# A four-layer gated transformer stack: value quarters made in place, joined loads on two queues, and small steps moved off VectorE

**Trace summary.** How to read it: one execution, slowest core, us unless ns; L and a number is a source line. 1 busy time by engine, 2 the same in 40 slices (tenths; PEclk the granted TensorE clock), 3 DMA queues, 4 the chain that set the end, 5 groups by cost and what they waited for, 6 DMA issues and landing times.

```text
span 245.6 us, 5608 instructions; the slowest of 8 cores (231.7 to 245.6 us)
## 1 busy us (share of the span) xinstructions
PE 199.3 (81%) x2094; PEld 139.8 (57%) x2094; DVE 182.2 (74%) x563; ACT 131.3 (53%) x279; POOL 87.5 (36%) x162
## 2 busy tenths in 40 slices
PE   0098798875898999965899997898758599799994
PEld 0096577332477997524788885545534357475343
DVE  0746758899865676998667789778997557984874
ACT  2017753573465646844464643255876537684383
POOL 7455152557687310577813123204230010000100
PEclk9999759999799999999799999558999869999999
DMA  4999960010120000012000016100218400000001
GB/s 78 284 298 302 275 212 3 1 21 13 26 34 3 3 0 0 3 42 43 0 5 4 1 59 148 59 1 0 68 40 159 81 0 3 1 3 3 0 3 43
DMA packets 18728, 14.25 MB, mean 58 GB/s; under 512 B 12227, under 2 KB 16010, under 8 KB 18573
## 3 DMA queue, kind: packets, MB, share of 16 engines
q1 hardware_dynamic: 18701, 13.89, 21.8%
HBM read 12.44 MB, written 0.27 MB: 52 GB/s over the span
## 4 chain that ended last, share of the span: by engine, by line
PE 49%; DVE 30%; issue 5%; ACT 5%; DMA 5%; SPq 4%; DVEq 0%; POOL 0%
PE ps_all L1488 7%; PE ps_all L1470 4%; PE ps_all L1630 4%; DVE wide_b L1220 3%; DVE den L1206 3%; PE ps_all L1535 3%; PE ps_all L1523 3%; PE ps_all L1592 3%; PE ps_all L1480 2%; DMA ctx_t<-in_ctx_t 2%; PE ps_all L1612 2%; DMA v_pad<-in_v 2%; PE ps_all L1821 2%; DVE den L1210 2%; PE ps_all L1772 2%
## 5 line engine op out<-in xcount | busy, mean ns | idle before, releaser
L608 POOL TENSOR_TENSOR rstd<-rstd,minus_half 128x1 f32<-128x1 f32 x40 | 22.0, 554 | 64.1 <-DVE rstd L1130 64.0
L1152 DVE TENSOR_REDUCE mx<-ps_all 128x8 f32<-128x512 f32 (+1 forms) x24 | 20.7, 866 | 15.4 <-PE ps_all L1592 5.9
L1470 PE MATMUL ps_all<-still 128*128 128x256 bf16 x136 | 24.0, 288 | 8.3 <-POOLq L621 2.8
L608 POOL TENSOR_TENSOR wide_a<-wide_a,wide_b 128x512 f32<-128x512 f32 x16 | 21.9, 1388 | 17.0 <-DVE wide_b L1220 16.9
L847 ACT COPY wide_a<-ps_all 128x512 f32<-128x512 f32 (+1 forms) x24 | 17.3, 726 | 17.4 <-PE ps_all L1488 11.2
L1470 PEld LDWEIGHTS ps_all<-still 128*128 128x128 bf16 x136 | 12.8, 103 | 19.2 <-issue 4.0
L1488 PE MATMUL ps_all<-ident,wide_b 128*128 128x128 f32 x128 | 19.8, 288 | 0.7 <-ACT wide_b L861 0.3
L847 ACT COPY wide_c<-ps_all 128x128 f32<-128x128 f32 (+2 forms) x24 | 11.8, 495 | 11.0 <-PE ps_all L1790 4.9
L1562 PE MATMUL ps_all<-w_qkv,qt 128*128 128x512 f32 x32 | 15.3, 601 | 1.9 <-ACT qt L869 1.9
L861 ACT ACTIVATE wide_b<-wide_b 128x512 f32<-128x512 f32 (+1 forms) x20 | 14.2, 716 | 4.2 <-DVE wide_b L1155 4.2
L1155 DVE TENSOR_TENSOR wide_b<-ps_all,mx 128x512 f32<-128x512 f32 (+1 forms) x20 | 15.8, 792 | 0.4
(11 more groups left out here) (244 smaller groups left out, 525.5 us busy)
## 6 DMA issues: line engine op xcount, KB each, us to landing
w_qkv<-in_w_qkv SPq DMA_DIRECT2D x2, 768.0 KB, 9.0
w<-in_w SPq DMA_DIRECT2D x3, 384.0 KB, 9.6
raw<-in_tern SPq DMA_DIRECT2D x1, 1024.0 KB, 13.3
wide_c<-wide_c SPq DMA_DIRECT2D x16, 64.0 KB, 2.1
wide_a<-in_k SPq DMA_DIRECT2D x4, 256.0 KB, 2.9
wide_a<-in_k SPq DMA_DIRECT2D x8, 128.0 KB, 4.8
v_pad<-in_v SPq DMA_DIRECT2D x8, 128.0 KB, 5.1
conv_rep<-in_conv_w SPq DMA_DIRECT2D x1, 768.0 KB, 5.2
```

Source lines behind the costliest of these rows:

```text
L608: return gp.tensor_tensor(o, a, b, op)
L1152: v.tensor_reduce(most, of, AX.X, ALU.max).then_inc(*done(f"{n}_max"))
L1470: mm(ps_all[:, bank, 0:STILL], still[:, 0:P], still[:], start=True, stop=True)
```

**Starting point.**

| | before |
|---|---|
| time, median of 3 runs | 244.37 us (243.2 to 245.71) |
| span of the profiled execution, slowest core | 245.6 us |
| spans of the other cores | from 231.7 us |
| TensorE busy | 199.3 us, 81% |
| VectorE busy | 182.2 us, 74% |
| ScalarE busy | 131.3 us, 53% |
| GpSimd busy | 87.5 us, 36% |
| chain that ended last | PE 49%, DVE 30%, issue 5%, ACT 5%, DMA 5%, SPq 4% |

**Reference program.**

```python
def xattn0(src, tgt, src_mask, tgt_mask, W_src, W_tgt, W_out):   # 8 heads of 16
    key, val = split((src @ W_src.T + b_src) * src_mask, 2)
    q = (tgt @ W_tgt.T + b_tgt) * tgt_mask
    attn = softmax(where(src_mask == 0, -inf, q @ key.T / 4))
    return concat([tgt, attn @ val]) @ W_out.T + b_out

def layer(x, ...):                                   # twice, 8 heads of 64
    h = shift_token(x)
    q, k, v = split(h @ wqkv, 3)
    q = q / clip(norm(q), 1e-12) * qs                # k likewise
    q, k = rotary_xpos(q, k)
    x = x + local_attention(q, k, v) @ wo
    h = shift_token(x)
    h = (h - mean) / sqrt(var + 1e-05) * lg + lb
    a, g = split(h @ w1 + b1, 2)
    return x + (a * gelu(g)) @ w2 + b2
```

**Patch.**

- Values: TensorE writes each quarter (batch by parity of head) straight into the half of the partitions where it is read, with the columns of the weights rearranged on the host; the copies by DMA are gone, and the mask has a second column for the swapped rows.
- Loads: inputs are joined into fewer transfers (`head`, `source`, `mask_rows`); `source` and `w_first` are issued by ScalarE's queue, the rest by SyncE. Keys and values of the third and fourth block get buffers of their own and are loaded earlier; biases go to DRAM and back after five of the other loads instead of after all.
- Epsilon: a constant third group of statistics with variance epsilon and no elements of weight in the mean is aggregated with the others, so the addition is gone.
- Floor: a Relu and a bias of the logarithm on ScalarE in place of a maximum on VectorE.
- Gated biases: added as rows by small bf16 products on TensorE; gelu and gating are one instruction each over 384 columns instead of three over 128.
- `ORDER`, `BANK_TABLE` and `WARM_TABLE` are new throughout.

```diff
@@ value quarters, first block and layers (TensorE)
-                for c in range(2):
-                    mm(ps("l0a_kv", 0, D), ctx_t[:, e, c, :], w_src[:, c, D:2 * D], start=(c == 0), stop=False)
...
+                for slot in range(2):
+                    for c in range(2):
+                        for half in range(2):
+                            b = slot ^ half
+                            mm(ps("l0a_kv", 64 * slot, 64)[64 * half:64 * half + 64, :], ctx_t[:, e, c, 64 * b:64 * b + 64],
+                               w_src[:, c, D + 64 * half:D + 64 * half + 64], start=(c == 0), stop=False)
...
-                    m = mm(ps(f"{n}_v"), hs, w_qkv[:, L, 2 * INNER:3 * INNER], start=True, stop=True)
+                    for slot in range(2):
+                        for half in range(2):
+                            b = slot ^ half
+                            m = mm(ps(f"{n}_v", 256 * slot, 256)[64 * half:64 * half + 64, :], hs[:, 64 * b:64 * b + 64],
+                                   w_qkv[:, L, 2 * INNER + 256 * half:2 * INNER + 256 * half + 256], start=True, stop=True)
...
-                    pe.wait_ge(signal(f"{n}_dup{s}"), 32)
@@ gated biases (TensorE, ScalarE, VectorE)
+                            at = BIAS_AT["up"] + ((2 * L + half) * FFC + c) * P
+                            mm(ps(f"{n}_hid", half * BANK + c * P, P), rows[:, at:at + P], row_sel[:], start=True, stop=False)
                             m = mm(ps(f"{n}_hid", half * BANK + c * P, P), w_1[:, L, half, c, :], ht[:, s, :],
-                                   start=True, stop=True)
+                                   start=False, stop=True)
...
-                    for c in range(FFC):
-                        n_op = a.activation(wide_b[:, s, c * P:c * P + P], ps(f"{n}_hid", BANK + c * P, P), ACT.Gelu,
-                                            bias=b_1[:, L, 1, c:c + 1])
-                    n_op.then_inc(*done(f"{n}_bent"))
+                    a.activation(wide_b[:, s, 0:FFC * P], ps(f"{n}_hid", BANK, FFC * P), ACT.Gelu).then_inc(*done(f"{n}_bent"))
...
-                    for c in range(FFC):
-                        part = slice(c * P, c * P + P)
-                        m = stt(wide_a[:, s, part], ps(f"{n}_hid", c * P, P), b_1[:, L, 0, c:c + 1],
-                                wide_b[:, s, part], ALU.add, ALU.mult)
-                    m.then_inc(*done(f"{n}_gated"))
+                    tt(wide_a[:, s, 0:FFC * P], ps(f"{n}_hid", 0, FFC * P), wide_b[:, s, 0:FFC * P], ALU.mult
+                       ).then_inc(*done(f"{n}_gated"))
@@ floor (VectorE to ScalarE)
-                    ts(den[:, s, :], den[:, s, :], 1e-24, None, ALU.max).then_inc(*done(f"{n}_floor"))
+                    a.activation(den[:, s, :], den[:, s, :], ACT.Relu, bias=less_floor[:, 0:1]).then_inc(*done(f"{n}_floor"))
...
-                    a.activation(den[:, s, :], den[:, s, :], ACT.Ln).then_inc(*done(f"{n}_ln"))
+                    a.activation(den[:, s, :], den[:, s, :], ACT.Ln, bias=floor[:, 0:1]).then_inc(*done(f"{n}_ln"))
@@ epsilon (VectorE, GpSimd)
-                    v.bn_aggr(mv[:, s, :], stats[:, s, 0, :]).then_inc(*done(f"{n}_var"))
...
-                    ts(rstd[:, s:s + 1], mv[:, s, 1:2], eps, None, ALU.add).then_inc(*done(f"{n}_eps"))
+                    v.bn_aggr(mv[:, s, :], stats[:, s, at:at + 9]).then_inc(*done(f"{n}_var"))
...
-                    tt(rstd[:, s:s + 1], rstd[:, s:s + 1], minus_half[:, 0:1], ALU.pow).then_inc(*done(f"{n}_rstd"))
+                    tt(rstd[:, s:s + 1], mv[:, s, 1:2], minus_half[:, 0:1], ALU.pow).then_inc(*done(f"{n}_rstd"))
@@ loads
-        FIRST = ("xin0", "narrow", "w_src", "ctx_t0", "first_bias", "masks", "xin1", "w_first", "mask_rows", "ctx_t1",
-                 "bias")
-        REST = ("turning", "w_qkv0", "w_o", "w_10", "w_2", "ctx", "lens", "tern", "w_qkv1", "w_11", "w_ends", "experts", "taps",
-                "b_t1", "w_third")
+        FIRST = ("head0", "first_bias", "masks", "head1", "mask_rows", "bias")
+        ALSO_FIRST = ("source0", "w_first", "source1")
+        REST = ("turning", "w_qkv0", "w_o", "w_10", "w_2", "tern", "ctx", "lens", "w_qkv1", "w_11", "w_ends", "experts", "taps",
+                "b_t1", "w_third", "k_two", "v_two")
...
+            for group in ALSO_FIRST:
+                for to, of in LOADS[group]:
+                    act.dma_start(to, of).then_inc(signal(f"{group}_in"), 16)
             a.preload_act_table_set(GELU_SET)
```

More of the change, by code:

```diff
@@ L98 @@
     "sp": """
-        l0a_dup l0f0_dup l0f1_dup second third store
+        keys3 values3 store
         """.split(),
     "load": """
-        rest0 rest1 rest2 rest3 rest4 rest5 rest6 rest7 rest8 rest9
-        rest10 rest11 rest12 rest13 rest14 kept fetched
+        rest0 rest1 rest2 rest3 rest4 kept fetched rest5 rest6 rest7 rest8 rest9
+        rest10 rest11 rest12 rest13 rest14 rest15 rest16
         """.split(),
@@ L111 @@
     "prep": """
-        biases lens_f search count plug centred steps turn0 turn1 ends clipped0 clipped1 clipped2 clipped3
+        first_rows mask_rows biases lens_f search count plug centred steps turn0 turn1 ends clipped0 clipped1 clipped2 clipped3
         """.split(),
@@ L222 @@
-l3g_qt 5677 1 l3g_qts
-l3g_out 3121 1 l3f_x
+plugs 4444 1 plug
+means 0000 1 centred
+ternary_all 4444 1 steps
+l0a_kv 2051 1 l0a_k
+l0a_yt 3414 1 l0a_ht
+l0a_q 3246 1 l0a_qs
+l0a_sc 2646 2 l0a_sub
+l0a_pt 4705 1 l0a_pts
+l0a_pv 3000 2 l0a_o
+l0a_ot 3534 1 l0a_ots
+l0a_out 4504 1 l0a_x
+l0f0_yt 1310 1 l0f0_hs
+l0f0_qk 5202 2 l0f0_turned
+l0f0_v 7155 1 l0f0_vs
+l0f0_qkt 6665 2 l0f0_qts
+l0f0_sc 4011 2 l0f0_sub
+l0f0_pt 0045 1 l0f0_pts
+l0f0_pv 5304 2 l0f0_o
+l0f0_ot 6304 1 l0f0_ots
+l0f0_wo 6304 1 l0f0_y1
@@ new lines @@
+l0f0_sh 3300 1 l0f0_y
+l0f0_lt 3612 1 l0f0_lts
+l0f0_hid 2155 2 l0f0_gated
+l0f0_out 2635 1 l0f0_x
+l0f1_yt 2633 1 l0f1_hs
+l0f1_qk 1352 2 l0f1_turned
+l0f1_v 4040 1 l0f1_vs
+l0f1_qkt 6003 2 l0f1_qts
+l0f1_sc 2455 2 l0f1_sub
+l0f1_pt 0423 1 l0f1_pts
+l0f1_pv 3155 2 l0f1_o
+l0f1_ot 1125 1 l0f1_ots
+l0f1_wo 1124 1 l0f1_y1
+l0f1_sh 4426 1 l0f1_y
+l0f1_lt 5126 1 l0f1_lts
+l0f1_hid 0020 2 l0f1_gated
+l0f1_out 5565 1 l0f1_x
+l1a_yt 2620 1 l1a_ht
+l1a_out 0250 1 l1a_x
+l1f_yt 0252 1 l1f_ht
+l1f_lg 6616 1 l1f_o
@@ new lines @@
+l1f_ot 0200 1 l1f_ots
+l1f_out 2210 1 l1f_x
+l2a_yt 6060 1 l2a_ht
+l2a_sc 1431 2 l2a_sub
+l2a_pt 0000 1 l2a_pts
+l2a_pv 5615 1 l2a_o
+l2f_qt 0055 1 l2f_qts
+l2f_hid 2105 1 l2f_pre
+l2g_qt 2010 1 l2g_qts
+l2g_out 0020 1 l2g_x
+l3a_yt 2155 1 l3a_ht
+l3a_qkv 6400 2 l3a_part l3a_vs
+l3a0_sc 6340 2 l3a0_sub
+l3a1_sc 2240 2 l3a1_sub
+l3a0_pt 4602 2 l3a0_pts
+l3a0_pv 7667 1 l3a0_os
+l3a1_pt 4620 2 l3a1_pts
+l3a1_pv 4624 1 l3a1_os
+l3a_tt 4620 1 l3a_o
+l3a_ot 3710 1 l3a_ots
+l3a_out 3614 1 l3a_x
+l3f_qt 3442 1 l3f_qts
@@ L224 @@
+l3f_hid 0230 1 l3f_act
+l3g_qt 2343 1 l3g_qts
+l3g_out 2020 1 l3f_x
 """
 WARM_TABLE = """
[L229 to L263, removed]
+means 6 0 0 0
+l0a_kv 0 4 0 0
+l0a_yt 0 0 0 1
+l0a_q 0 0 3 0
+l0a_sc 2 0 0 0
+l0a_pt 0 1 1 0
+l0a_ot 0 0 0 4
+l0f0_yt 0 1 5 0
+l0f0_qk 0 0 0 13
+l0f0_v 4 0 1 0
+l0f0_qkt 2 1 0 0
+l0f0_sc 6 3 0 0
+l0f0_pt 5 0 0 0
+l0f0_sh 0 1 0 0
+l0f0_out 0 1 0 0
+l0f1_v 0 0 0 10
+l0f1_qkt 0 0 2 0
+l0f1_pt 0 3 0 0
+l0f1_out 0 0 0 2
+l1a_out 0 0 2 1
@@ L264 @@
+l1f_yt 0 0 0 7
+l1f_lg 2 0 5 1
+l1f_ot 2 5 0 0
+l1f_out 0 0 14 0
+l2a_yt 4 0 0 0
+l2a_sc 0 0 3 0
+l2a_pv 0 0 3 1
+l2f_qt 0 5 0 14
+l2g_qt 4 9 1 0
+l2g_out 0 0 0 2
+l3a_yt 0 0 3 2
+l3a_qkv 0 0 9 0
+l3a1_sc 1 0 0 0
+l3a_tt 0 4 0 0
+l3a_ot 3 0 0 0
+l3a_out 1 0 0 1
+l3g_qt 2 3 0 2
+l3g_out 0 7 2 0
 """
@@ L344, in flamingo_stack @@
         plus_round = sb("plus_round", [P, 1])
-        narrow = sb("narrow", [P, sum(WIDTH.values())])
+        head = sb("head", [P, sum(WIDTH.values()) + TILES * D])
         behind = sb("behind", [P, ROW, HELD])
@@ L472, in mask_rows @@
             return rows[:, at:at + ROW]
-        more = slice(1, TILES)
+        near, half_src = sum(WIDTH.values()) + D, 4 * D + CTX
         LOADS = {
-            "xin0": [(xin[:, 0, :], d["x"][0])],
-            "narrow": [(narrow[:], d["narrow"])],
+            "head0": [(head[:, 0:near], d["head"][:, 0:near])],
+            "head1": [(head[:, near:], d["head"][:, near:])],
             "first_bias": [(first_bias[:], d["bias"].rearrange("p j -> (p j)")[0:2 * D].partition_broadcast(3))],
-            "w_src": [(w_src[:], d["w_src"])],
-            "ctx_t0": [(ctx_t[:, 0, :, :], d["ctx_t"][0])],
+            "source0": [(source[:, 0:half_src], d["source"][:, 0:half_src])],
+            "source1": [(source[:, half_src:], d["source"][:, half_src:])],
             "masks": [(mask_row[:], d["mask_f"].partition_broadcast(P))],
-            "xin1": [(xin[:, more, :], d["x"][more].rearrange("i p d -> p i d"))],
             "w_first": [(w_first[:], d["w_first"])],
-            "ctx_t1": [(ctx_t[:, more].rearrange("p i a k -> p i (a k)"),
-                        d["ctx_t"][more].rearrange("i p a k -> p i (a k)"))],
```

(125 more changed lines are left out.)

363 lines of the change are left out of this document (139 added, 224 removed).

**Effect.** Faster: a run takes 4.9% less time than it did.

| | before | after |
|---|---|---|
| time, median of 4 runs | 244.94 us | 232.93 us (232.05 to 233.13) |
| ratio, 95% interval | | 0.9505 (0.9451 to 0.956) |
| span of the profiled execution, slowest core | 245.6 us | 231.1 us |
| spans of its eight cores | 231.7 to 245.6 us | 226.7 to 231.1 us |
| granted clock of its cores | 0.923 to 0.985 | 0.991 to 1.000 |

The kernel became 5.0% faster, about twice what was forecast.

What follows compares the result with a forecast made beforehand. TensorE was taken to bound the kernel. From 244.4 us: 3 off for the start, 4 off for VectorE, 3 added for quarters and biases, 2 off for gaps, giving 238.4, stated as 238 us, range 232 to 244.

Steps and rivals of the forecast that it cites:

- TensorE bounds the kernel, with VectorE woven in: Whole kernel once data is there: TensorE busy 199.3 of 245.6 us, 49% of the last-ending chain, VectorE 30%.
- The start comes 3 us earlier: Start: one joined weights-and-context transfer heading a second queue, issued some 4 us earlier, first product 3 us earlier.
- VectorE loses 13 us, 4 of them on the path: VectorE: epsilon additions (5.7 us), floors (5.6 us) and merged gating (2 us) save 13 of 182.2 us, 4 on the chain.
- The value quarters add 2 us: Value products: four of 256 columns replace two passes of 512 (8.9 us in all); partial overlap assumed, 2 us added.
- The gated biases add 1 us on TensorE: Gated biases on TensorE: 48 small added products, costing 1 us.
- The copies between halves cost nothing visible: Value copies between halves: products reading them waited 0.2 us, so removing them gives order, not time.
- 2 us for gaps filled by the new order, and fillers that may grow without cost: Replanned turns across the kernel: 2 us gained from filled gaps; idle fillers (24.0 us) may grow without cost.
- The way to a slower kernel, with the clock dropping for longer: TensorE: about 6 us more matmul work, longer clock drops, start gain lost waiting for layer weights: 248 us; slower chance 0.09.

**Why the kernel got faster, and where the prediction was right and wrong.**

**The main cause is TensorE's granted clock.** The kernel went from 244.94 to 232.93 us. The clock was at 0.92 to 0.94 on seven of eight cores before and is at 0.99 to 1.00 after. On the second chip, where the kernel was tried in variants, the results give the span and the clock of each core in 19 executions of the kernel before, 152 in all. The 10 with a clock of 0.98 or more average 233.9 us, the 44 below 0.93 average 244.2 us, all together 241.0 us. The 32 core spans of the kernel after average 230.4 us, all at 0.985 or more. The slowest core, which makes the time, averages 245.9 us before and 232.1 us after. So the 13.8 us between them are 3.5 us at equal clock (233.9 - 230.4), 7.1 us of clock in the mean (241.0 - 233.9), and 3.2 us because cores whose clock dips at different times spread, and the slowest counts (245.9 - 241.0 less 232.1 - 230.4). By this count three quarters are clock; over the executions that lie closest to the fastest of their kernel (four before, three after) it is 9.2 of 12.9 us. It stays an estimate, since cores with the full clock may also have begun earlier: in the one execution profiled, the core at 0.985 had its first product 1.4 us ahead of the mean.

What holds the clock up is fillers, products of a constant that no result reads, and order together. With the filler products left out of the kernel after it took 240.45 us instead of 233.82, at clocks of 0.88 to 0.95. With 177 more of them in the kernel before that one fell from 247.88 to 242.56 us, at 0.94 to 0.99, and its 12 core spans at 0.98 or more averaged 233.8 us, the same as without them: those fillers cost nothing at full clock. With no fillers in either, the kernels took 248.67 and 240.45 us, at 0.88 and 0.93 in the mean, so the rest of the change also keeps the clock better by itself. The work taken off VectorE isn't what does it, as far as it was put back (the small additions without the wait that followed them): in the kernel after without fillers the mean clock stayed at 0.926 with it. The order, the quarters, the bias rows and the loads remain, and which of them does it wasn't isolated.

The page "TensorE: Matmul & The Clock Gate" of the Trainium skill (Part 1, HAM oscillation — how this bites in real kernels) says that pauses in TensorE's work make its clock fall back to half, 1.2 GHz. The rows agree: on core 1 of the kernel before TensorE did nothing from 53.34 to 56.33 us, and from 58.00 to 61.00 us its granted clock was 0.50, which is 1.2 GHz. On core 5, where TensorE was busy for 1.54 of the 3 us from 150 on, it was 0.50 from 154 to 166 us.

Point by point:

- *TensorE bounds the kernel, with VectorE woven in*: right. The chain after is 57% TensorE (49% before) and 21% VectorE (30% before).
- *The start comes 3 us earlier*: the direction was right, the term was too large. The transfer was issued 4.4 us earlier, but took 10.88 us to land instead of 5.76; over the eight cores the first product came 1.9 us earlier (11.1 instead of 13.0 us), and the slowest core began 0.8 us later than the slowest core before. The forecast had charged 1 us for the shared bandwidth.
- *VectorE loses 13 us, 4 of them on the path*: it lost 4.9 us. Of the 4 us, 1.2 to 2.0 were measured, by putting like instructions back at unchanged order (235.77 against 233.82 us), rather too little since they came back cheaper. The step that failed: it took the floor's 702 ns as work. See the last section; a wait on GpSimd was in it, and a like wait came back in the scaling of the keys, 4.0 us in all.
- *The value quarters add 2 us*: mis-sized. Four products were taken to overlap only partly, but a stage took 1.08 us instead of 1.02 at the full clock: 0.5 us over eight stages, 1.2 us counted to the start of the next product.
- *The gated biases add 1 us on TensorE*: mis-sized. A stage of six products stepped at 0.24 us before (1.42 us, 82.53 to 83.95) and steps at 0.333 us with its bias rows (2.0 us). That is 0.58 us a stage and 4.6 us over eight. The 3.5 us gained at equal clock are what is left after this cost.
- *The copies between halves cost nothing visible*: right on the slowest core. On core 3 of the kernel before one value product waited 1.0 us for such a copy.
- *2 us for gaps filled by the new order, and fillers that may grow without cost*: this is the term that failed most. Fillers were counted as neutral. They were worth 4.9 to 6.6 us, depending on which executions are counted, and the rest of the change kept the clock higher besides (0.93 against 0.88 with no fillers in either). The profile before held the hint: one core at 0.985 finished in 231.7 us, while seven at 0.92 to 0.94 needed 239.4 to 245.6.
- *The way to a slower kernel, with the clock dropping for longer*: it named the right quantity, TensorE's clock, and got the sign of its change wrong.

The forecast of 238 us had the kernel faster and its range of 232 to 244 held 232.93 us, but near the low end. That it did is in part luck: the bias rows cost 3.6 us more than counted and VectorE's work gave 2 us or more less, and the clock made up for both. Its sum gave 6 us in all, and the part that moved the most, the clock, stood in none of its terms.

**What to carry to other kernels.**

Ahead of any sum of durations, set the cores of one execution side by side, span against granted clock. If the same program takes 231.7 us on a core at 0.985 and 245.6 on one at 0.923, the clock is a term of its own, and on eight cores it counts twice, since the slowest core makes the time. The mean clock alone doesn't give the price: without its fillers the kernel before fell from 0.94 to 0.88, and its time stayed the same (ratio 0.9966, 0.9892 to 1.0039). A product that no result reads, in a wait of TensorE, can be worth more than work taken off another engine, and a change to one table of such products can be tried alone. A small instruction with a strangely long mean (702 ns for 16 columns) should be opened: here its minimum (160 ns) told what it costs, and most of the rest was a wait.

**What the runs showed of the hardware.**

**A short VectorE instruction waited out a long one of GpSimd.** The floor in the kernel before, a maximum over 128x16 elements, lasted from 160 to 1283 ns:

```profile
L1210 DVE TENSOR_SCALAR den<-den x8: 160/695/1283, 47.9 to 111.3; 128x16 f32<-128x16 f32 x8
```

The timelines of VectorE and GpSimd in that stretch of the kernel before (core 5; start, duration):

```profile
57.09 1.22 DVE L1210 TENSOR_SCALAR den<-den 128x16 f32<-128x16 f32 x1
```

```profile
55.41 2.88 POOL L608 TENSOR_TENSOR wide_a<-wide_a,wide_b 128x512 f32<-128x512 f32 x2 [1.25 <-DVE wide_b L1220]
```

The floor ends at 58.31 us, GpSimd's pair at 58.29. When GpSimd was idle (47.88 us) the same floor took 0.17 us. In the kernel after GpSimd signals the keys before it begins on the queries, so VectorE scales the keys while GpSimd works:

```profile
53.81 1.77 DVE L1222 TENSOR_TENSOR wide_b<-wide_a,rden 128x512 f32<-128x512 f32 x1
...
58.96 0.68 DVE L1222 TENSOR_TENSOR wide_b<-wide_a,rden 128x512 f32<-128x512 f32 x1
```

```profile
53.77 1.26 POOL L602 TENSOR_TENSOR wide_a<-wide_a,wide_b 128x512 f32<-128x512 f32 x1 [0.18 <-issue]
```

GpSimd ends at 55.03 us; VectorE's instruction ends 0.55 us later, a little less than its own length. Before, all eight took 675 to 693 ns. The page "SBUF — State Buffer" of the Trainium skill (Who interferes with whom) says that VectorE and GpSimd share a pair of ports as an exclusive lock, and names both forms seen here: a `tensor_scalar` can take it when its operands, in SBUF, allow the mode with two ports, and a `tensor_tensor` with both inputs in SBUF contends with GpSimd's reads. These rows agree.

**The clock differs between cores that run the same program in the same execution**: 0.923 to 0.985 before, though TensorE was idle for nearly as long on the two cores compared (46.3 and 44.5 us). What tips one core and not its neighbour isn't shown by these runs.
